# Projections with their bias in extra columns, values in plain fp32, and scores that start fourteen heads behind the maxima

## The chip, the cores and the metric

One Trainium2 chip runs the same program on its 8 cores, each core on two of the 16 batch rows. There is no exchange between cores. The time is the device time in microseconds (us) of the slowest core.

## The reference

Two residual layers on `x` of 16 x 256 x 256. The first is an attention of 16 heads of 16 columns; queries come from a second sequence `seq2`, keys and values from `x` (masked by length), and one more key and value per query comes from `seq2` itself:

```python
query = seq2 + b_self
key = jnp.concatenate([seq1 + b_prev, seq2 + b_self], 1)
value = jnp.concatenate([seq1, seq2], 1)
q, k, v = query @ Wq + bq, key @ Wk + bk, value @ Wv + bv       # split in 16 heads
score_prev = einsum(q, k[:l1]) * SCALE                          # SCALE = 1/4, -inf where masked
score_self = (q * k[l1:]).sum(-1) * SCALE
weights = softmax(concatenate([score_prev, score_self], -1))
x = x + (weights[..., :-1] @ v[:l1] + weights[..., -1:] * v[l1:]) @ Wo + bo
```

The second layer gates `x`, runs 16 decaying sums over time, blends them, multiplies by a GELU of a projection, projects once more and normalises. The change leaves it alone, apart from where its small constants are prepared.

## The kernel before

Everything is written out by hand: each engine has one list of instructions in a fixed order, and semaphores tie the lists together. A core holds its two batch rows (b = 0 and 1) in SBUF. PSUM is eight banks in four pairs, `m_bank`, `s_bank`, `o_bank` and `x_bank`. The list `uses` gives every product its bank and says whose reading frees it; `bank(name, b)` waits for that.

**Front.** SP loads the weights and rows. To keep precision at the fp32r rate, each operand is cut in two: `cut` (VectorE) masks the low bits, `cut_copy` (ScalarE) copies the top part to fp32r, `rest` (VectorE, or GpSimd for wk and wv) subtracts to get the remainder. `split_product` (L390) is then three matmuls for each block, twelve for one projection. There are five kinds: q, k, ks (the self key), vs and vp (self and key values), each for two batch rows. `bias_product` (L372, eight plain fp32 records of one or two columns) projects `b_self` and `b_prev`, once for wq and once for wk; VectorE adds these to `bq` and `bk`. `keep_warm` (L411) is a matmul on constants whose result nobody reads.

**Parts.** ScalarE adds the bias to q and k (L708). Each is then taken apart in three bf16 parts: ScalarE rounds (`q_high`, L714), VectorE subtracts (`middle`, L912), ScalarE rounds again, VectorE subtracts again (`lower`, L917). DMAs of SP (and GpSimd for one part) lay the parts out by head in `q_stack` and `k_stack` (`stack_parts`, L302), with rows for the mask and for minus the maximum.

**Heads.** For each of 32 heads (two batch rows of 16) TensorE computes the scores once for the row maximum (`max_scores`, L446, in an `m_bank`), VectorE reduces them (`maximum`, L941). After eight heads `top_parts` takes the maxima apart in three bf16 parts, TensorE transposes them (`top_rows`, L455), ScalarE copies them (L739) and SP writes them into `q_stack` (`stack_max`, L338). Then `scores` (L466, in an `s_bank`) computes the scores again with the maximum subtracted, ScalarE takes `exp` (`weights`, L753), and `values` (L479) multiplies four heads at a time with v. All 16 maxima of batch row 0 are done first, then those of row 1 beside the scores of row 0, then the scores of row 1 beside the steps that follow row 0's attention (sums, output projection, hidden, input gate).

**Tail.** From the last `values` on comes the second layer for both batch rows.

## Time and profile before

| | us |
|---|---|
| median of 3 runs | 126.13 (124.94 to 126.97) |
| the profiled execution | 125.37 |
| its span, slowest core (3) | 123.6 |
| spans of the 8 cores | 121.6 to 123.6 |
| busy in the span: PE / VectorE / ScalarE / GpSimd | 106.6 / 82.8 / 52.6 / 40.1 |

The span runs from the first to the last instruction of a core; 125.37 less 123.6 leaves 1.77 us around it. Busy time of PE counts a matmul from its start to a modelled end, so matmuls that follow each other overlap. PE steps are read from start to start.

### The profile page before, as it was taken

What the parts mean: (1) busy time and instruction counts of PE and PEld (TensorE: products, weight loads), DVE (VectorE), ACT (ScalarE), POOL (GpSimd) and SP (SyncE); (2) the same over time, 40 slices, a digit from 0 to 9 for tenths busy, and PEclk for the clock granted to TensorE, in tenths of its full rate; (3) what the DMA queues carried; (4) which work ended last, traced back from release to release, by engine and by line L of the source; (5) the groups of instructions that cost most, each with busy time, mean ns of one, the idle gap of its engine ahead of it and who ended that gap; (6) DMA issues with size and microseconds to landing.
All of it is one profiled execution on the core that took longest, in us unless ns stands there. A gap on an engine that the chain in (4) does not pass through costs nothing.

```text
span 123.6 us, 1987 instructions; the slowest of 8 cores (121.6 to 123.6 us)
## 1 busy us (share of the span) xinstructions
PE 106.6 (86%) x701; PEld 76.9 (62%) x701; DVE 82.8 (67%) x186; ACT 52.6 (43%) x106; POOL 40.1 (32%) x57
## 2 busy tenths in 40 slices
PE   5899999996867979996899898797999999899830
PEld 1469999983622435452675465576779988798410
DVE  2389937519799897986685992156997266709671
ACT  4144686692651047784767541637311212020200
POOL 6427406000341003000039920008364828541120
PEclk9999999999995599999999999999999999999997
DMA  3894037877785000000000000000000000000202
GB/s 59 192 325 103 15 92 227 257 213 211 185 290 191 4 5 0 7 0 4 5 4 0 0 5 0 0 0 0 0 0 5 3 3 0 0 0 0 85 0 85
DMA packets 6905, 7.95 MB, mean 64 GB/s; under 512 B 1486, under 2 KB 4880, under 8 KB 6896
## 3 DMA queue, kind: packets, MB, share of 16 engines
q1 hardware_dynamic: 6688, 7.44, 21.1%
q0 software_dynamic: 208, 0.40, 1.2%
q8 instruction: 5, 0.08, 0.3%
q14 instruction: 4, 0.03, 0.1%
HBM read 4.03 MB, written 0.52 MB: 37 GB/s over the span
## 4 chain that ended last, share of the span: by engine, by line
PE 59%; DVE 15%; issue 10%; POOL 5%; DMA 3%; ACT 3%; POOLq 1%; DVEq 0%; SPq 0%; ACTq 0%
PE x_bank L390 8%; PE o_bank L479 7%; PE o_bank L372 6%; DVE row_max L941 6%; PE x_bank L372 6%; PE m_bank L446 5%; PE s_bank L466 5%; POOL qk_room L1325 4%; DMA soma_room<-in_wq 3%; PE m_bank L523 3%; PE m_bank L390 2%; PE s_bank L390 2%; PE o_bank L411 2%; DVE qf L1001 2%; PE m_bank L372 2%
## 5 line engine op out<-in xcount | busy, mean ns | idle before, releaser
L753 ACT ACTIVATE probs<-s_bank 128x512 f32<-128x512 f32 x32 | 18.4, 597 | 16.7 <-PE s_bank L466 16.4
L941 DVE TENSOR_REDUCE row_max<-m_bank 128x2 f32<-128x512 f32 x32 | 21.2, 688 | 6.2 <-PE m_bank L446 6.1
L446 PE MATMUL m_bank<-k_stack,q_stack 97*128 97x256 bf16 x64 | 14.1, 307 | 4.1 <-DVE row_max L941 3.5
L446 PEld LDWEIGHTS m_bank<-k_stack,q_stack 97*128 97x128 bf16 x64 | 4.7, 103 | 12.9 <-DVE row_max L941 10.6
L466 PE MATMUL s_bank<-q_stack,k_stack 100*128 100x256 bf16 x64 | 11.7, 274 | 0.9 <-ACT probs L753 0.7
L479 PE MATMUL o_bank<-probs,v_ones 128*32 128x256 f32 x128 | 8.6, 385 | 1.6 <-ACT probs L753 1.6
L1316 POOL TENSOR_TENSOR state_in<-far_in,mod_n 128x512 f32<-128x512 f32 (+1 forms) x4 | 4.6, 1168 | 12.0 <-DVE mod_n L1015 12.0
L466 PEld LDWEIGHTS s_bank<-q_stack,k_stack 100*128 100x128 bf16 x64 | 5.4, 99 | 4.6 <-ACT probs L753 2.9
L1325 POOL TENSOR_TENSOR qk_room<-qk_room 128x448 f32<-128x448 f32 (+2 forms) x6 | 5.9, 978 | 7.1 <-DVE qk_room L1044 7.0
L411 PE MATMUL o_bank<-warm 128*128 128x512 bf16 x18 | 6.9, 545 | 1.4 <-DVE warm L1104 1.4
L1325 POOL TENSOR_TENSOR qk_room<-qk_room,v_self 128x384 f32<-128x384 f32 (+3 forms) x8 | 5.9, 743 | 2.6 <-DVE v_self L1044 1.4
L479 PEld LDWEIGHTS o_bank<-probs,v_ones 128*32 128x32 f32 x128 | 3.3, 109 | 4.8 <-ACT probs L753 2.8
L411 PE MATMUL s_bank<-warm 128*128 128x512 bf16 x13 | 6.3, 485 | 0.0
L1334 POOL TENSOR_SCALAR soma_room<-blend,pow_col 128x256 f32<-128x256 f32 x2 | 1.1, 554 | 15.7 <-DVE blend L1176 15.7
L1306 POOL TENSOR_TENSOR self_pv<-v_self,self_p 128x512 f32<-128x512 f32 x2 | 2.5, 1242 | 9.4 <-issue 9.4
L1295 POOL TENSOR_TENSOR far_in<-consts,sp 128x768 f32<-128x768 f32 x1 | 1.5, 1491 | 12.0 <-DVE sp L1148 12.0
L411 PEld LDWEIGHTS o_bank<-warm 128*128 128x128 bf16 x18 | 2.2, 134 | 4.3 <-issue 2.2
L1001 DVE TENSOR_TENSOR_SCAN qf<-sp_u,x1t 128x256 f32<-128x256 f32 x4 | 4.7, 1210 | 0.0
L1329 POOL TENSOR_TENSOR rstd<-var_eps,minus_half 128x2 f32<-128x2 f32 x2 | 1.4, 706 | 8.7 <-DVE var_eps L1086 8.7
L1026 DVE SCALAR_TENSOR_TENSOR kf<-qf,x1t 128x512 f32<-128x512 f32 x2 | 1.6, 824 | 3.8 <-ACT qf L800 3.8
L703 ACT ACTIVATE x_top<-x_bits 128x512 fp32r<-128x512 f32 x4 | 2.5, 630 | 3.3 <-DVE x_bits L898 3.3
L975 DVE TENSOR_TENSOR den<-s_bank,self_p 128x16 f32<-128x16 f32 x2 | 0.3, 170 | 4.9 <-PE s_bank L488 4.9
(297 smaller groups left out, 282.0 us busy)
## 6 DMA issues: line engine op xcount, KB each, us to landing
q_stack<-qk_room SPq DMA_DIRECT2D x12, 128.0 KB, 2.9
k_stack<-qk_room SPq DMA_DIRECT2D x9, 128.0 KB, 2.4
x2t<-in_x2t SPq DMA_DIRECT2D x2, 256.0 KB, 5.5
xt<-in_xt SPq DMA_DIRECT2D x2, 256.0 KB, 6.1
wg<-in_wg SPq DMA_DIRECT2D x1, 512.0 KB
out<-result SPq DMA_DIRECT2D x2, 256.0 KB, 2.0
k_stack<-qk_room POOLq DMA_DIRECT2D x3, 128.0 KB, 3.3
soma_room<-in_wq SPq DMA_DIRECT2D x1, 256.0 KB, 3.9
```

Source lines behind the costliest of these rows:

```text
L372: ins = mm(dst, lhs(k), rhs(k), start=(k == (kbs[0] if first is None else first)), stop=(k == (kbs[-1] if last_of is None else last_of)))
L390: last = mm(dst[:, E * n:E * n + E], x[:, k, blk(n)], y[:, k, :], start=(k == 0 and i == 0), stop=(k == NB - 1 and i == 2))
L411: mm(dst[:, :], warm[:, 0:P], warm[:, :], start=True, stop=True)
L446: last = mm(dst[:, T * t:T * t + T], q_stack[b][rows, slot(h), blk(t)], k_stack[b][rows, slot(h), :], start=True, stop=True)
L466: last = mm(dst[:, T * k:T * k + T], k_stack[b][rows, slot(h), blk(k)], q_stack[b][rows, slot(h), :], start=True, stop=True)
L479: last = mm(dst[32 * j:32 * j + 32, T * (g % 2):T * (g % 2) + T], v_ones[b][:, k, h, :], probs[:, h % 8, k, :], start=(k == 0), stop=(k == ...
L523: last = mm(dst[:, T * e:T * e + T], wg[:, k, blk(e)], x1t[b][:, k, :] if k < NB else ctx_t[:, k - NB, :], start=(k == 0), stop=(k == 2 * ...
L753: fn(probs[:, h % 8, :, :], halves(bank_of[f"a{h}", b]), ACT.Exp).then_inc(probs_ready.sem, 1)
L941: v.reduce_max(row_max[b][:, :, h], halves(bank_of[f"m{h}", b]), AX.X).then_inc(max_ready.sem, 1)
L1001: last = v.tensor_tensor_scan(ctx_t[:, c, :], sp_u[:, 0:1].to_broadcast([P, T]), x1t[b][:, c, :], 0.0, ALU.mult, ALU.add)
L1316: last = g.tensor_tensor(state_in[:, lo:hi, :], far_in[:, lo:hi, :], mod_n[:, k, :].unsqueeze(1).to_broadcast([P, hi - lo, D]), ALU.mult)
L1325: g.tensor_tensor(rows, rows, near_p[n % len(near_p)][:, :, 0:CH - n], ALU.add).then_inc(near_added.sem, 1)
```

## The change

The weights `Wk`, `Wq` and all rows are still cut in two; `Wv` isn't. What moves:

- The rows are loaded with two more columns that hold `b_self` or `b_prev`, 258 in place of 256. For b = 0, q, k and ks are products of 258 columns, so that the projected shift comes out in column 256 of the bank, and VectorE adds it to `bq` or `bk` (`bias_of`). The two `bias_product` calls are gone; 14 `keep_warm` stand ahead of the first product in place of 7 and 5; no `keep_warm` is left among the heads.
- ScalarE makes the top bf16 part straight from PSUM with the bias (`high`), VectorE makes the residual straight from PSUM (`middle`, one `scalar_tensor_tensor` per block). A whole q is still written (`whole_q`), a whole k is not. `SCALE` moves from q into the scale of `exp`.
- vs and vp are plain fp32 matmuls of the whole rows and the whole `Wv`. They and ks of b = 1 are done in quarters, one behind each maximum.
- The maxima of both batch rows are one run of 32 heads, and `scores` runs 14 heads behind. From head 9 to 17 of the scores three banks go round, the third is an `x_bank`. `values` is done in halves.
- ScalarE issues the DMA of the maxima. SP loads five of the last weights earlier and four later. VectorE, ScalarE and GpSimd prepare the small constants (softplus, blend softmax, powers) earlier; GpSimd takes the `rest` of wq, two of the `lower` and two multiplications from VectorE.

```diff
-DVE_BIAS, DVE_EXP, DVE_BLEND, DVE_NEAR, DVE_DONE = 6, 11, 16, 22, 24
+DVE_TAUS, DVE_LOG, DVE_SOFT, DVE_EXP, DVE_BLEND, DVE_NEAR, DVE_DONE = 2, 3, 8, 10, 15, 16, 18
...
-WARM, WARM_LATER = 7, 5
+LAG = 14
+THREE = range(9, 18)
+TX = T + 2
+WARM = 14
...
+        three = s_bank + [x_bank[1]]
+        uses += [(f"a{s % H}", s // H, three[s % 3] if s in THREE else s_bank[s % 2], (probs_ready, s // H, s % H + 1))
+                 for s in range(B * H)]
...
+            def natural(name, done, b, rows, weights, ts=range(NB), ks=range(NB)):
+
+                for t in ts:
+                    dst = bank(name, b) if t == 0 and 0 in ks else bank_of[name, b]
+                    last = product(dst[:, E * t:E * t + E], lambda k: rows[:, k, blk(t)], lambda k: weights[:, k, :],
+                                   ks, 0, NB - 1)
+                    if t == NB - 1 and NB - 1 in ks:
+                        last.then_inc(done.sem, 1)
...
+            def by_block(name, done, b, weights, rows, each_block, es=range(NB), ks=range(NB)):
+
+                for e in es:
+                    if b == 0:
+                        dst = bank(f"{name}{e}", b)[:, 0:TX]
+                    else:
+                        dst = (bank(name, b) if e == 0 and 0 in ks else bank_of[name, b])[:, T * e:T * e + T]
+                    n = TX if b == 0 else T
+                    split_product(dst, done, [lambda k, p=p: p[:, k, blk(e)] for p in weights],
+                                  [lambda k, p=p: p[:, k, 0:n] for p in rows], ks, each_block or e == NB - 1)
...
+            after_max = {**quarters(0, ks_of, 1), **quarters(4, vs_of, 0), **quarters(8, vp_of, 0),
+                         **quarters(12, vs_of, 1), **quarters(18, vp_of, 1)}
...
+            for n in range(B * H + LAG):
+                if n >= LAG:
+                    s = n - LAG
+                    scores(s // H, s % H)
+                if n < B * H:
+                    max_scores(n // H, n % H)
...
+            def high(part, name, made, done, bias, b, es=range(NB)):
+
+                for e in es:
+                    if b == 0:
+                        act.wait_ge(biases_made, e + 1 + (NB if name == "k" else 0))
+                    wait(act, made, b, e + 1 if b == 0 else NB)
+                    fn(part[b][0][:, e, :], block_of(name, b, e), ACT.Identity, bias=bias[:, e:e + 1])\
+                        .then_inc(done.sem, 1)
...
+                dst = q_stack[b][TOP_ROW:TOP_ROW + NPARTS, :, :].rearrange("r (h e) t -> r h e t", e=NB)[:, :, e, :]
+                act.dma_start(dst, top_t[b][:, e, :]).then_inc(max_stacked[e][b], 16)
...
-            act.wait_ge(set_dve, 2)
+            act.wait_ge(set_dve, DVE_TAUS)
             fn(sp_u[:, :], sp_t[:, :], ACT.Exp).then_inc(set_act, 1)
+            act.wait_ge(set_dve, DVE_LOG)
+            fn(sp_t[:, :], sp_u[:, :], ACT.Ln).then_inc(set_act, 1)
+            act.wait_ge(set_dve, DVE_SOFT)
+            fn(sp_u[:, 0:1], sp[:, D + 1:D + 2], ACT.Exp, scale=-1.0).then_inc(set_act, 1)
...
+            def bias_of(bias, name, made, source, e):
+
+                wait(dve, made, 0, e + 1)
+                v.tensor_tensor(bias[:, e:e + 1], bank_of[f"{name}{e}", 0][:, T:T + 1],
+                                cols[:, COLS[source] + e:COLS[source] + e + 1], ALU.add).then_inc(biases_made, 1)
...
+                for e in es:
+                    wait(dve, high, b, e + 1 if b == 0 else NB)
+                    v.scalar_tensor_tensor(res[:, e, :], block_of(name, b, e), bias[:, e:e + 1], part[b][0][:, e, :],
+                                           ALU.add, ALU.subtract).then_inc(res_made.sem, 1)
...
+            blend_maximum()
+            self_products(0)
+            middle_q(1)
+            blend_softmax()
+            for n in range(B * H):
+                maximum(n // H, n % H)
+                if n == 1:
+                    middle_k(1)
+                if n == 5:
+                    self_products(1)
```

How the lists of the engines change at three places. First TensorE's start, before (`cols` and `soma_room` hold the shift and Wq, `warm` the constants):

```order
1 L411 MATMUL o_bank<-warm 128x512 x7
2 L372 MATMUL o_bank<-cols,soma_room 128x1 x4
3 L411 MATMUL o_bank<-warm 128x512 x5
4 L390 MATMUL x_bank<-x_rest,wq_top 128x256
5 L390 MATMUL x_bank<-x_top,wq_rest 128x256
```

and changed:

```order
1 L420 MATMUL o_bank<-warm 128x512 x14
2 L390 MATMUL x_bank<-x_rest,wq_top 128x258
3 L390 MATMUL x_bank<-x_top,wq_rest 128x258
```

The bias product between the two runs of `warm` is gone, and the first product has 258 columns.

Second, VectorE from the remainder of the first rows of x to the first self product, before:

```order
9 L903 TENSOR_TENSOR x_rest0<-xt0,x_bits 128x512
10 L1119 TENSOR_TENSOR bias_q<-o_bank0,cols 128x2
11 L1120 TENSOR_SCALAR bias_q<-bias_q 128x2
12 L898 TENSOR_SCALAR x2_bits<-x2t1 128x512
13 L903 TENSOR_TENSOR x2_rest1<-x2t1,x2_bits 128x512
14 L898 TENSOR_SCALAR x_bits<-xt1 128x512
15 L903 TENSOR_TENSOR x_rest1<-xt1,x_bits 128x512
16 L898 TENSOR_SCALAR temporal<-gate_room 128x512
```

and changed (`self_pv` and `attn` hold the residuals of q and k, `x_bank` and `s_bank` their products):

```order
11 L931 TENSOR_TENSOR x2_rest0<-x2t0,x2_bits 128x516
12 L926 TENSOR_SCALAR o_t<-mixed 128x512
13 L936 TENSOR_TENSOR bias_q<-x_bank0,cols 128x1
14 L926 TENSOR_SCALAR x_bits<-xt0 128x516
15 L931 TENSOR_TENSOR x_rest0<-xt0,x_bits 128x516
16 L936 TENSOR_TENSOR bias_q<-x_bank1,cols 128x1
17 L945 SCALAR_TENSOR_TENSOR self_pv<-x_bank0,bias_q,qk_room0 128x256
18 L945 SCALAR_TENSOR_TENSOR self_pv<-x_bank1,bias_q,qk_room0 128x256
19 L936 TENSOR_TENSOR bias_kp<-s_bank0,cols 128x1
20 L926 TENSOR_SCALAR x2_bits<-x2t1 128x516
21 L936 TENSOR_TENSOR bias_kp<-s_bank1,cols 128x1
22 L945 SCALAR_TENSOR_TENSOR attn<-s_bank0,bias_kp,qk_room0 128x256
```

The cuts of batch row 1 now stand behind work that waits for the products of batch row 0.

Third, TensorE among the heads, before, in the middle of batch row 0's maxima (L446 is the maximum's product, L455 the transpose of the maxima):

```order
145 L446 MATMUL m_bank<-k_stack,q_stack 128x256 x2
146 L411 MATMUL s_bank<-warm 128x512
147 L446 MATMUL m_bank<-k_stack,q_stack 128x256 x2
148 L455 MATMUL x_bank<-ident_b,top_part 24x128 x2
149 L446 MATMUL m_bank<-k_stack,q_stack 128x256 x2
```

and changed, where the scores (L495) come in (L475 is the maximum's product, L381 a quarter of the values):

```order
96 L475 MATMUL m_bank<-k_stack,q_stack 128x256 x2
97 L381 MATMUL x_bank<-gate_room,x2t 128x256
98 L459 MATMUL x_bank<-head_of,self_prod 128x8 x4
99 L475 MATMUL m_bank<-k_stack,q_stack 128x256 x2
100 L381 MATMUL x_bank<-gate_room,x2t 128x256
101 L495 MATMUL s_bank<-q_stack,k_stack 128x256 x2
102 L475 MATMUL m_bank<-k_stack,q_stack 128x256 x2
103 L381 MATMUL x_bank<-gate_room,x2t 128x256
```

A quarter of the values stands where a `warm` stood, and the scores of head 0 stand ahead of the 15th maximum instead of behind all 16 of batch row 0.

## Rows read from the trace of the kernel before

**Rows 1.** Chain that ended last, in order of time: start us, us, what

```profile
1.17 3.91 DMA soma_room<-in_wq
...
5.21 1.84 PE o_bank L372 x8
...
9.21 2.56 PE x_bank L390 x12
11.77 1.50 PE o_bank L372 x8
...
24.06 2.93 PE x_bank L390 x24
...
77.30 1.11 PE o_bank L479 x16
```

**Rows 2.** Stretches of the span: length, busy us (instructions) by engine, granted clock

```profile
27.26:44.46 17.20, 13.50 (x71) 6.73 (x70) 15.41 (x31) 5.25 (x13) 2.99 (x2) 0.80 0.57 166
44.46:57.15 12.69, 11.64 (x110) 5.98 (x110) 10.49 (x27) 9.09 (x19) 1.06 (x1) 1.00 0.01 3
57.15:78.41 21.26, 18.91 (x164) 11.87 (x164) 14.33 (x37) 11.20 (x23) 8.23 (x13) 1.00 0.01 2
78.41:123.60 45.19, 37.34 (x210) 30.71 (x210) 27.25 (x64) 11.47 (x25) 17.72 (x20) 0.98 0.03 12
```

**Rows 3.** Timeline, VectorE's row maxima: first, four in a row, last

```profile
27.26 0.69 DVE L941 TENSOR_REDUCE row_max<-m_bank 128x2 f32<-128x512 f32 x1 [2.50 <-PE m_bank L446]
...
34.45 2.49 DVE L941 TENSOR_REDUCE row_max<-m_bank 128x2 f32<-128x512 f32 x4
...
56.45 0.69 DVE L941 TENSOR_REDUCE row_max<-m_bank 128x2 f32<-128x512 f32 x1 [0.97 <-PE m_bank L446]
```

**Rows 4.** Timeline, VectorE's cuts of x2 and x, and GpSimd's remainder of wk

```profile
6.68 0.43 DVE L898 TENSOR_SCALAR x_bits<-x2t 128x512 int32<-128x512 int32 x1 [0.35 <-DMA x2t<-in_x2t]
...
8.39 1.27 POOL L1282 TENSOR_TENSOR wk_rest<-mixed,o_t 128x512 fp32r<-128x512 f32 x1 [3.57 <-DVE o_t L898]
8.45 1.49 DVE L898 TENSOR_SCALAR x_bits<-xt 128x512 int32<-128x512 int32 x1 [0.22 <-DMA xt<-in_xt]
```

**Rows 5.** Groups by line and shape: busy us, mean ns of one, idle before

```profile
L903 DVE TENSOR_TENSOR x_rest<-x2t,x_bits 128x512 fp32r<-128x512 f32 x2 | 1.4, 691 | 0.1
...
L935 DVE SCALAR_TENSOR_TENSOR self_prod<-s_bank,bias_ks,qf 128x256 f32<-128x256 f32 x2 | 0.9, 479 | 0.0
...
L953 DVE CAST top_part<-top 128x16 bf16<-128x16 f32 x4 | 0.7, 174 | 0.1
...
L753 ACT ACTIVATE probs<-s_bank 128x512 f32<-128x512 f32 x32 | 18.4, 597 | 16.7 <-PE s_bank L466 16.4
L703 ACT ACTIVATE x_top<-x_bits 128x512 fp32r<-128x512 f32 x4 | 2.5, 630 | 3.3 <-DVE x_bits L898 3.3
```

**Rows 6.** Timeline of SP, six and one DMA issues; page part 6, time to landing

```profile
16.02 3.80 SPq L302 DMA_DIRECT2D q_stack<-qk_room  x6
...
40.12 0.81 SPq L338 DMA_DIRECT2D q_stack<-top_t  x1
...
q_stack<-qk_room SPq DMA_DIRECT2D x12, 128.0 KB, 2.9
```

**Rows 7.** Timeline of ScalarE: a change of table and the logarithm behind it

```profile
26.50 1.28 ACT L834 ACT_TABLE_LOAD   x1
27.79 0.22 ACT L834 ACTIVATE sp_t<-sp_u 128x18 f32<-128x18 f32 x1
```

**Rows 8.** Stretches of one us around the low granted clock, columns as in rows 2

```profile
34.00:35.00 1.00, 0.00 (x0) 0.00 (x0) 0.97 (x2) 0.55 (x4) 0.37 (x1) 1.00 0.90 287
37.00:38.00 1.00, 1.00 (x4) 0.28 (x3) 0.93 (x4) 0.00 (x0) 0.57 (x1) 0.50 0.91 272
42.00:43.00 1.00, 1.00 (x4) 0.41 (x3) 0.83 (x2) 0.00 (x0) 0.00 (x0) 0.50 0.00 0
```

**Rows 9.** Timeline of TensorE: a plain fp32 projection

```profile
66.98 1.99 PE L372 MATMUL x_bank<-qk_room,wo 128*128 128x256 f32 x8
```

More of the change, by code:

```diff
@@ L109, in build @@
         ident = sb("ident", [P, P])
+        wq_parts, wk_parts, wv_parts = ([sb(f"w{n}_{part}", [P, NB, E], F32R) for part in ("top", "rest")]
+                                        for n in "qkv")
         head_of = sb("head_of", [P, H // NB])
@@ L137, in col @@
             return cols[:, at:at + 1]
-        xt, x2t = each("xt", [P, NB, T]), each("x2t", [P, NB, T])
-        x_parts, x2_parts = ([[sb(f"{n}_{part}{b}", [P, NB, T], F32R) for part in ("top", "rest")] for b in range(B)]
+        xt_room, x2t_room = each("xt", [P, NB, TX]), each("x2t", [P, NB, TX])
+        xt, x2t = ([room[:, :, 0:T] for room in rooms] for rooms in (xt_room, x2t_room))
+        x_parts, x2_parts = ([[sb(f"{n}_{part}{b}", [P, NB, TX], F32R) for part in ("top", "rest")] for b in range(B)]
                              for n in ("x", "x2"))
-        x_bits, x2_bits = sb("x_bits", [P, NB, T]), sb("x2_bits", [P, NB, T])
+        x_bits_room, x2_bits_room = sb("x_bits", [P, NB, TX]), sb("x2_bits", [P, NB, TX])
+        x_bits, x2_bits = x_bits_room[:, :, 0:T], x2_bits_room[:, :, 0:T]
         qf, kf = each("qf", [P, NB, T]), each("kf", [P, NB, T])
@@ L252, in build @@
+        for b, four in ((0, m_bank + x_bank[::-1]), (1, s_bank + o_bank)):
             later = [("on0", num_chain, 2), ("on1", num_chain, 4), ("at", attn_t_ready, 1), ("wo", x1_ready, 1),
@@ L558, in from_states @@
             def from_states(b):
+                pe.wait_ge(set_pool, POOL_PREPARED)
                 dst = bank("yt", b)
@@ L646, in output_bias @@
                 last.then_inc(set_pe, 1)
-            values(0, 3)
-            between = {1: [lambda: top_rows(1, 1)], 2: [lambda: sums_natural(0)], 3: [blend_rows], 4: [output_bias],
-                       7: [lambda: attended(0)], 9: [lambda: attention_out(0)],
-                       12: [lambda: hidden(0)], 14: [lambda: input_gate(0)]}
-            for h in range(H):
-                scores(1, h)
-                if h >= 5 and h % 4 == 1:
-                    values(1, h // 4 - 1)
-                for stage in between.get(h, ()):
-                    stage()
@@ L658, in _, with quarters @@
-            values(1, 3)
+            pe.wait_ge(set_dve, 1)
+            for _ in range(WARM):
+                keep_warm(o_bank[1])
+            pe.wait_ge(wq_copied, 1)
+            pe.wait_ge(wq_rested, 1)
+            q_of(0)
+            pe.wait_ge(wk_copied, 1)
+            pe.wait_ge(wk_rested, 1)
+            k_of(0)
+            ks_of(0)
+            q_of(1)
+            k_of(1)
+            pe.wait_ge(loaded_ident, 48)
+            self_of(0)
+            def quarters(first, product_of, b):
+                return {first + NB * n + k: (product_of, b, (n,), (k,)) for n in range(NB) for k in range(NB)}
@@ new lines, in _ @@
+            for n in range(B * H + LAG):
[4 more added lines that the diff above has]
+                    max_scores(n // H, n % H)
+                    if n == 4:
+                        pe.wait_ge(loaded_wv, 16)
+                    if n in after_max:
+                        product_of, b, ns, ks = after_max[n]
+                        product_of(b, ns, ks)
+                    if n == 9:
+                        top_rows(0, 0)
+                    if n == 12:
+                        self_of(1)
+                if n >= LAG:
+                    if s >= 5 and s % 4 in (1, 2):
+                        values((s // 4 - 1) // 4, (s // 4 - 1) % 4, s % 4 - 1)
+                    for stage in after_score.get(s, ()):
+                        stage()
@@ L660, in _ @@
+            for k in range(NB):
+                values(1, 3, k)
             sums_natural(1)
@@ L933, in self_products @@
                     wait(dve, pe_self, b - 1, 1)
+                if b == 0:
+                    for e in range(NB):
+                        v.tensor_tensor(bias_ks[:, e:e + 1], block_of("ks", 0, e, TX)[:, T:T + 1],
+                                        cols[:, COLS["bk"] + e:COLS["bk"] + e + 1], ALU.add).then_inc(biases_made, 1)
+                    dve.wait_ge(biases_made, 3 * NB)
                 for e in range(NB):
-                    last = v.scalar_tensor_tensor(self_prod[:, e, :], halves(bank_of["ks", b])[:, e, :],
+                    last = v.scalar_tensor_tensor(self_prod[:, e, :], block_of("ks", b, e),
                                                   bias_ks[:, e:e + 1], qf[b][:, e, :], ALU.add, ALU.mult)
```

452 lines of the change are left out of this document (197 added, 255 removed).

## Prediction

> **What bounds the kernel now.** I read the chain of waits first, then the busy times of the stretches between the marks that it gives, then the timeline around each mark. The chain starts with the load of wq, until 5.08; then TensorE has 1.84 us of bias product for wq, later 1.50 us for wk, and between them the q product at 9.21 [rows 1]. The first row maximum starts on VectorE at 27.26, the last one ends at 56.45 + 0.69 = 57.15 [rows 3], the last product with the values ends at 77.30 + 1.11 = 78.41 [rows 1], and a tail of 45.19 follows [rows 2]. So the span of 123.6 falls into a front of 27.26, a run of maxima of 29.89, a stretch C of 21.26 and the tail.
>
> What the reader should see in them: in the first part of the run, up to 44.46, VectorE is busy 15.41 of 17.20 us and TensorE idles; in the second TensorE is busy 11.64 of 12.69, VectorE 10.49; in C TensorE is busy 18.91 of 21.26 [rows 2]. The bound changes from stage to stage, and each engine has slack where another has none. The change mixes these stages, so I sum it stage by stage.
>
> **The front: where the first row maximum lands.** TensorE loses both bias products, 3.34 us of chain [rows 1]. That is not the gain, as the new order makes VectorE and ScalarE the late ones; I walk them.
> - The load of x2 sets the cut at 6.68 [rows 4], as before. GpSimd now takes wq's remainder, from about 5.65 for 1.27 us as for wk. Beside such an operation VectorE's cut took 1.49 instead of 0.43 and ended 0.28 after GpSimd [rows 4], so this one ends at about 7.2. Remainder 0.69 on VectorE beside the copy 0.63 on ScalarE [rows 5]: q starts at 8.0.
> - VectorE: cut of wk until 8.4. `bias_of` waits for half of q. A split matmul takes 2.56 / 12 = 0.213 us at the lower clock level of 1.2 GHz, 2.93 / 24 = 0.122 at the upper of 2.4 [rows 1]; the 14 `keep_warm` run without a gap ahead of q, so I take the upper: half of q is there at 8.9. GpSimd issues two DMAs of constants (0.6 each, as on SP [rows 6]) ahead of wk's remainder, which ends at 9.7; the cut of x waits for it and ends at 10.0, its remainder at 10.7. Then a bias, two q residuals of 0.44 (two `self_prod` of this form overlap to 0.88, 0.479 each [rows 5]) with a top part on ScalarE between (256 columns, I take 0.45, below the 0.63 for 512 [rows 5]): 11.8. Bias of k, cut of the next x2, bias: 12.65. The k residuals wait for ScalarE (two top parts and a rounding of q): 13.95. Remainder, two `lower`, a cut and a remainder, 4 x 0.69 + 0.43 with gaps: 17.3. ScalarE writes the whole q until 18.1, self products take 1.3 (19.4), q residuals of b = 1 wait for their top parts (20.65), the blend softmax of five small operations takes 1.1: **21.8** for the first row maximum.
> - TensorE meanwhile needs 1.47 for a product of twelve: k at 10.75, ks behind it, q of b = 1 at 14.75, k at 17.35, self scores until 20.2. The first maximum's product is done at 20.5, hidden. At the lower level it is done at 22.5, 0.7 after VectorE.
> - SP: ahead of the last part stand two rows of constants and eight issues, no load; it is issued at 17.5 (six issues take 3.80) and lands by 20.4 (2.9) [rows 6]. This is hidden by 1.4 us; what it is late beyond that is lost.
>
> 21.8 against 27.26: **-5.5**. Bounds: VectorE's own work without any wait ends at 19.2 (-8.1); with twice the waits that I found it ends at 25 (-2.3). I take the walk.
>
> **The run of 32 maxima.** One maximum costs VectorE 2.49 / 4 = 0.62 at most, 0.60 from start to start [rows 3]. Heads 0 to 13 run without scores: 14 x 0.60, residuals of k 0.9 and self products 0.9 (four operations like `self_prod` [rows 5]), one `top_parts` of six operations at 0.19 with their gaps (174 ns [rows 5]), 1.15: 11.4. TensorE beside it needs 0.24 for the maximum, and 0.37 for a quarter of ks or 1.72 / 4 = 0.43 for a quarter of values (eight records of the fp32 projection take 1.99 with a modelled end [rows 9], some 1.72 from start to start), about 9.8 in all: covered by VectorE's 11.4; without that cover each quarter costs its 0.4. Plain fp32 costs TensorE 0.3 a projection more than split, and saves VectorE, ScalarE and GpSimd the cut, copy and remainder of wv. The first scores wait for the first maxima: transposes, a copy and a DMA that takes 0.81 to issue and up to 2.9 to land [rows 6]; I charge 0.8.
>
> Heads 14 to 31 (18 steps) have scores beside maxima. TensorE: 18 x 0.44, seven halves of values 3.7, four quarters 1.7, transposes 0.4: 13.7. VectorE: 18 x 0.60 and two `top_parts`: 13.1. ScalarE: 18 `exp` at 0.55 (597 ns less their overlap [rows 5]), three copies, two copies of maxima with an issue of 0.7 behind each: 14.0. Before, the same mix took 12.69 where the busiest engine worked 11.64 [rows 2], a factor 1.09, which gives 15.4. The run takes 11.4 + 0.8 + 15.4 = 27.6 against 29.89: **-2.3**. Bounds: VectorE's 24.5 with no wait (-5.4), and 31 if the 1.1 to 1.7 of quarters come on top of the old length (+1.1).
>
> **Stretch C.** Two scores more lie ahead of the last maximum than before; of the 18.91 on TensorE [rows 2], half a group of values (0.5) and one head's scores (0.22) are gone: 18.2. Of its idle 2.35 I keep 0.4, the wait for the last `exp`; the others (values waiting for `exp`, sums waiting for values) get some heads of room. 18.6 against 21.26: **-2.6**, between -3.1 (no idle) and 0. Late next could be the near weights, a chain over GpSimd and VectorE from the blend rows on, which stand at head 5 instead of 3 of batch row 1; VectorE, busy 14.33 in C before [rows 2], has 4.3 left in 18.6, and if it doesn't do, the 2.6 are lost again. The tail is the same code: 45.19, cost 0.
>
> **Sum.** 5.5 + 2.3 + 2.6 = 10.4 off the profiled execution's 125.4: 115.0. The median of the runs is 126.1, 0.8 above that execution, within the runs' spread of 2 us; I stay with **115.0**.
>
> **A rule weighed against the trace.** The change puts a logarithm between two exponentials at the very start, two changes of ScalarE's table ahead of wq's copy. In the trace a change took 1.28 us, and the logarithm started 0.01 behind it [rows 7]. So the logarithm ends at 4.5, before wq lands at 5.08 [rows 1], and the second change at 5.8, before x2 does: free. The Trainium skill, "ScalarE: Activation LUTs", section "What ACT_TABLE_LOAD costs", gives the same 1283 ns and adds some 1380 ns of drain to each change; an estimate by it would start q at about 10 and give 117. The rows show no such drain.
>
> **Rivals.**
> - *The clock falls among the heads.* Before, the granted clock was 1.00 in a microsecond without any matmul, then 0.50, the 1.2 GHz level, at 37 and still at 42 [rows 8]; a mean of 0.80 over 17.20 us [rows 2] is 6.9 us at that level. The fillers that stood there are gone, and between the first heads TensorE will idle. At the lower level a head costs TensorE 0.43 + 0.64 to 0.86 against VectorE's 0.60, so 6.9 us of it lose about 3.3, of which before paid up to 1.8 itself (VectorE's idle time there [rows 2]). Two such stretches on the slowest core: 118.5. Against it: the quarters fill the 0.6 us of a head.
> - *ScalarE becomes the bound* of the 18 mixed steps: its 14.0 is the largest of the three sums, and each DMA issue blocks the `exp` behind it. If the run takes 31 instead of 27.6: 118.4.
> - *The front's waits add up*, the first row maximum at 25: 118.2. For it: every link goes through three engines. Against: residuals from PSUM save two passes of ScalarE.
> - *Each table change holds ScalarE twice its 1.28* [rows 7]: 2.6 more ahead of wq's copy, 0.6 of it covered, q at 10: 117. The trace is against it. The skill's rule above would do this.
> - *Slower than before:* the clock stays at its lower level through run and C, for want of fillers. Their work on TensorE, 9.8 + 13.7 + 18.2 = 41.7, has 4.5 us of room in my 46.2; then every two us at the lower level lose one. From some 30 us on it eats the gain; with 35 it is 128. Against it: 6.9 us was all of it before.
>
> **How the numbers follow.** Chances: forecast 0.60, clock 0.13, ScalarE 0.12, front 0.08, table 0.03, slower 0.04. The forecast's own range is 111 to 118, from mixing the stages' bounds (all at once would be 108.8 and 124.2). The range 110.4 to 119.9 takes in the first four rivals; it leaves out the slower case and the ends of the others, some 0.15. A change of 2%, to 123.6 or 128.7, is about what a measurement of this kernel can tell from none. Faster by more 0.93, within 0.03 (all upper bounds together), slower 0.04.
>
> **What would show it.** Right: q's first matmul at 8.0 with steps of 0.12; first row maximum at 21 to 23, last one ending near 49.4; 18 to 19 us from there to the last product with values; 45 in the tail. Wrong: steps of 0.21 beyond 12 us, a granted clock of 0.50 over more than 7 us after 20, scores that wait for the DMA of the maxima by more than 1 us at heads 0, 8, 16 or 24, a matmul of 258 columns that takes more than one of 256, or a tail that grows as near weights come late.

## The result and the profile after

| | before | after |
|---|---|---|
| median of the runs, us | 125.64 (124.94 to 126.97) | 120.88 (119.81 to 122.09) |
| profiled execution, us | 125.37 | 119.81 |
| span of its slowest core, us | 123.6 (core 3) | 118.0 (core 4) |

The ratio is 0.961, with a 95% interval of 0.950 to 0.972: faster, but by 4.8 us and not by the 11.1 from 126.1 to the forecast 115.0, and 1.0 beyond the upper end of its range. The profiled execution gained 5.6; the other executions of the changed kernel are 1.0 to 2.3 us above it. In some executions a die runs slower at a lower granted clock: the ratios leave these out, the medians of the time keep them.

The stretches of [rows 2] on core 4, with the run of maxima as one (length; busy us and instructions of TensorE, its weight loads, VectorE, ScalarE and GpSimd; granted clock, DMA share, GB/s):

```profile
22.89:54.10 31.21, 28.51 (x214) 17.55 (x212) 25.47 (x54) 15.37 (x30) 5.62 (x6) 0.95 0.37 102
54.10:73.15 19.05, 18.01 (x152) 10.85 (x150) 11.71 (x28) 9.74 (x19) 8.06 (x13) 1.00 0.01 2
73.15:118.00 44.85, 37.17 (x210) 30.72 (x210) 27.36 (x64) 11.46 (x25) 17.53 (x20) 0.98 0.04 13
```

The first maximum comes 4.4 us earlier than in [rows 3], stretch C is 2.2 shorter, the tail 0.3. But the run of maxima, which was to fall from 29.89 to 27.6, grew to 31.2: this is where the gain went. In it TensorE is busy 28.51 of 31.21 us and VectorE 25.47.

On core 0, at the upper clock level throughout the run, the run is split where the first scores come in:

```profile
22.50:34.00 11.50, 9.81 (x67) 7.31 (x67) 10.54 (x24) 3.46 (x7) 4.91 (x6) 1.00 0.76 186
34.00:52.90 18.90, 17.21 (x148) 9.09 (x146) 14.75 (x31) 12.29 (x24) 1.06 (x1) 1.00 0.21 58
```

Heads 0 to 13 take 11.5 (forecast 11.4 + 0.8), and VectorE is busy 10.54 in them. The 18 mixed steps take 18.9 where I had 15.4, and TensorE is busy 17.21 in them where I had charged 13.7. ScalarE is busy 12.29. The timeline of TensorE in some of these steps (L495 scores, L475 maxima, L508 half a group of values; in brackets its idle time and what ended it):

```profile
37.27 0.39 PE L495 MATMUL s_bank<-q_stack,k_stack 100*128 100x256 bf16 x2 [0.30 <-ACT probs L773]
...
39.43 0.39 PE L475 MATMUL m_bank<-k_stack,q_stack 97*128 97x256 bf16 x2 [0.70 <-DVE row_max L982]
...
43.64 0.39 PE L495 MATMUL s_bank<-q_stack,k_stack 100*128 100x256 bf16 x2 [0.20 <-DMA q_stack<-top_t]
...
44.72 0.39 PE L495 MATMUL s_bank<-q_stack,k_stack 100*128 100x256 bf16 x2 [0.47 <-ACT probs L773]
...
46.06 0.38 PE L475 MATMUL m_bank<-k_stack,q_stack 97*128 97x256 bf16 x2
46.38 0.64 PE L508 MATMUL o_bank<-probs,v_ones 128*32 128x256 f32 x8
46.95 0.39 PE L495 MATMUL x_bank<-q_stack,k_stack 100*128 100x256 bf16 x2
47.18 0.38 PE L475 MATMUL m_bank<-k_stack,q_stack 97*128 97x256 bf16 x2
47.40 0.38 PE L495 MATMUL s_bank<-q_stack,k_stack 100*128 100x256 bf16 x2
```

Waits of 1.7 us in all, three for another engine and one for a DMA. Beside them the steps are full: from start to start, a maximum's product takes 0.32 ahead of an fp32 product (46.06) and 0.22 ahead of a bf16 one (47.18), half a group of values 0.57 (46.38).

VectorE and GpSimd at the wait of 0.70 on core 0:

```profile
37.53 1.03 DVE L1002 CAST top_part<-top_res 128x16 bf16<-128x16 f32 x1
```

```profile
37.47 1.06 POOL L1349 TENSOR_TENSOR self_pv<-v_self,self_p 128x512 f32<-128x512 f32 x1 [8.69 <-ACT self_p L764]
```

A cast of 16 columns takes 1.03 us beside GpSimd's product; the same form took 0.174 in [rows 5]. The row maximum behind it is late, and TensorE waits for the bank that it frees.

The front on core 4: TensorE's first product of a maximum, VectorE's last operation ahead of it, SP's last issues for the stacks of q and k, the page's part 6, and the chain ahead of that product:

```profile
22.41 0.38 PE L475 MATMUL m_bank<-k_stack,q_stack 97*128 97x256 bf16 x2 [1.73 <-DMA q_stack<-qk_room]
```

```profile
21.29 0.29 DVE L1203 COPY blend<-blend_t 128x256 f32<-128x256 f32 x1
```

```profile
17.11 0.60 SPq L327 DMA_DIRECT2D q_stack<-qk_room  x1
17.76 0.93 SPq L327 DMA_DIRECT2D k_stack<-qk_room  x1
...
q_stack<-qk_room SPq DMA_DIRECT2D x12, 128.0 KB, 4.5
k_stack<-qk_room SPq DMA_DIRECT2D x9, 128.0 KB, 3.6
```

```profile
17.11 4.62 DMA q_stack<-qk_room
21.73 0.68 issue
```

VectorE's list ends at 21.58, 0.2 from the walked 21.8. TensorE waits 1.73 us for the stacks. The profile puts this wait down to q's, but q's last part has landed at 21.73, 0.68 ahead of the product. The last part to be issued is k's, at 17.76 (I had 17.5 for the last part); by the trace's semaphores it lands at 22.32, 4.6 us later and not the 2.9 of [rows 6], and the product starts 0.09 behind it, on all eight cores alike. And behind this wait the clock falls (stretches of one us, core 4):

```profile
22.00:23.00 1.00, 0.59 (x6) 0.57 (x7) 0.11 (x1) 0.89 (x3) 1.00 (x2) 1.00 1.13 112
24.00:25.00 1.00, 1.00 (x7) 0.84 (x6) 1.00 (x4) 0.00 (x1) 0.21 (x1) 0.50 1.01 377
26.00:27.00 1.00, 1.00 (x5) 0.63 (x4) 0.85 (x2) 0.36 (x1) 1.00 (x2) 0.50 1.16 236
```

About 3 us at the 1.2 GHz level on cores 2 to 5, whose heads 0 to 13 take 12.2 to 12.3; cores 0, 1, 6 and 7 stay at 2.4 GHz and take 11.5.

### The profile page after: what moved, and what is told of

Same layout as the page of the kernel before. It is cut to its first block, busy times and chain, and to the rows that moved or that the text cites. A ratio compares the mean times of both kernels' runs of the same rounds, so it can differ in the third digit from the quotient of the medians.

```text
span 118.0 us, 1903 instructions; the slowest of 8 cores (116.1 to 118.0 us)
## 1 busy us (share of the span) xinstructions
PE 99.1 (84%) x658; PEld 69.9 (59%) x658; DVE 79.2 (67%) x186; ACT 51.7 (44%) x105; POOL 44.7 (38%) x65
## 4 chain that ended last, share of the span: by engine, by line
PE 57%; DVE 14%; DMA 10%; issue 8%; ACT 5%; SPq 2%; POOLq 1%; POOL 1%; DVEq 0%
PE x_bank L381 7%; PE o_bank L508 7%; PE m_bank L475 5%; PE s_bank L495 5%; PE o_bank L381 5%; DMA x2t<-in_x2t 5%; DMA q_stack<-qk_room 4%; PE m_bank L381 4%; DVE row_max L982 3%; PE m_bank L553 3%; PE o_bank L553 3%; PE s_bank L381 2%; DMA q_stack<-top_t 2%; PE o_bank L390 2%; ACT probs L773 2%
## 5 line engine op out<-in xcount | busy, mean ns | idle before, releaser
L773 ACT ACTIVATE probs<-s_bank 128x512 f32<-128x512 f32 x29 | 16.9, 598 | 10.6 <-PE s_bank L495 9.7
L475 PE MATMUL m_bank<-k_stack,q_stack 97*128 97x256 bf16 x64 | 13.0, 286 | 2.9 <-DMA q_stack<-qk_room 1.7
L495 PE MATMUL s_bank<-q_stack,k_stack 100*128 100x256 bf16 x58 | 10.7, 275 | 1.2 <-ACT probs L773 1.0
L508 PE MATMUL o_bank<-probs,v_ones 128*32 128x256 f32 x128 | 10.0, 390 | 0.7 <-ACT probs L773 0.7
L475 PEld LDWEIGHTS m_bank<-k_stack,q_stack 97*128 97x128 bf16 x64 | 5.6, 103 | 6.2 <-DVE row_max L982 2.5
L495 PEld LDWEIGHTS s_bank<-q_stack,k_stack 100*128 100x128 bf16 x58 | 4.5, 99 | 6.7 <-ACT probs L773 3.0
L381 PE MATMUL x_bank<-gate_room,x2t 128*128 128x256 f32 x16 | 5.2, 411 | 0.0
L508 PEld LDWEIGHTS o_bank<-probs,v_ones 128*32 128x32 f32 x128 | 2.6, 108 | 4.3 <-issue 2.8
L1040 DVE TENSOR_TENSOR_SCAN qf<-sp_u,x1t 128x256 f32<-128x256 f32 x4 | 3.9, 1025 | 0.0
L390 PE MATMUL s_bank<-x_rest,wk_top 128*128 128x258 f32 (+1 forms) x8 | 2.4, 302 | 1.8 <-DVE x_rest L931 1.1
L718 ACT ACTIVATE x_top<-x_bits 128x516 fp32r<-128x516 f32 x4 | 2.5, 632 | 2.7 <-DVE x_bits L926 2.7
```

The costliest lines, as they stand in the source:

```text
L381: ins = mm(dst, lhs(k), rhs(k), start=(k == (kbs[0] if first is None else first)), stop=(k == (kbs[-1] if last_of is None else last_of)))
L390: last = mm(dst, x(k), y(k), start=(k == 0 and i == 0), stop=(k == NB - 1 and i == 2))
L475: last = mm(dst[:, T * t:T * t + T], q_stack[b][rows, slot(h), blk(t)], k_stack[b][rows, slot(h), :], start=True, stop=True)
L495: last = mm(dst[:, T * k:T * k + T], k_stack[b][rows, slot(h), blk(k)], q_stack[b][rows, slot(h), :], start=True, stop=True)
L508: last = mm(dst[32 * j:32 * j + 32, T * (g % 2):T * (g % 2) + T], v_ones[b][:, k, h, :], probs[:, h % 8, k, :], start=(k == 0), stop=(k == ...
L773: fn(probs[:, h % 8, :, :], halves(bank_of[f"a{h}", b]), ACT.Exp, scale=SCALE).then_inc(probs_ready.sem, 1)
```

## Experiments

Two theories for the mixed steps. **TensorE's list:** it is dearer than charged and bounds them. **Waits:** round trips to VectorE, ScalarE and the maxima's DMA bound them. The table gives, for the profiled execution, the median over the 8 cores of: start of the first maximum; from there to the first load of a score's operand; from there to the end of the last maximum (the mixed steps); from there to the start of the last product with the values (C, which in the forecast runs to that product's end, 0.4 later); and the span. Within one kernel the mixed steps and C agree to 0.1 us between cores (0.3 in e6) unless the clock falls, so 0.3 us can be read here. The tail is 45.3 in all of them, 45.6 before and with split values.

| kernel | first max | heads 0-13 | mixed | C | span | time | ratio to before, 95% |
|---|---|---|---|---|---|---|---|
| before | 26.60 | 15.70 | 13.29 | 20.81 | 122.2 | 125.64 | |
| after | 22.25 | 11.85 | 18.89 | 18.61 | 116.75 | 120.88 | 0.961, 0.950 to 0.972 |
| e1 filler, mixed steps | 22.45 | 12.20 | 21.69 | 18.61 | 120.2 | 122.89 | 0.977, 0.972 to 0.982 |
| e2 filler, heads 0-13 | 22.60 | 13.35 | 18.89 | 18.61 | 119.0 | 122.25 | 0.972, 0.965 to 0.980 |
| e3 values in the gap | 22.60 | 11.10 | 18.09 | 18.61 | 116.05 | 119.58 | 0.948, 0.941 to 0.954 |
| e4 self weights later | | | 18.09 | 18.61 | | 119.65 | 0.948, 0.940 to 0.955 |
| e5 = e3 + e4 | 22.85 | 11.10 | 17.49 | 18.61 | 115.45 | 119.01 | 0.945, 0.941 to 0.949 |
| e6 loads later | 22.00 | 12.85 | 18.74 | 18.61 | 118.35 | 121.14 | 0.960, 0.956 to 0.964 |
| e7 values split | 22.40 | 12.00 | 18.49 | 18.61 | 117.15 | 120.54 | 0.957, 0.952 to 0.962 |
| e8 = e5 + maxima earlier | 22.75 | 11.15 | 16.89 | 18.61 | 114.65 | 117.18 | 0.931, 0.928 to 0.934 |
| e9 q's stack alone | 21.80 | 12.40 | 18.74 | 18.61 | 117.1 | 119.96 | 0.956, 0.949 to 0.962 |
| e10 = e8 + e9 + GpSimd | 22.75 | 11.40 | 16.89 | 18.61 | 114.85 | 118.50 | 0.944, 0.935 to 0.952 |
| e11 two banks | 22.60 | 12.20 | 18.59 | 18.61 | 117.35 | 120.51 | 0.956, 0.947 to 0.964 |
| e12 = e8 + maxima by SP | 22.35 | 11.05 | 16.89 | 18.61 | 114.25 | 116.57 | 0.930, 0.924 to 0.936 |
| e13 = e12 + whole groups | 22.85 | 11.05 | 16.79 | 18.21 | 114.35 | 117.08 | 0.931, 0.927 to 0.936 |
| e14 = e12 + copy earlier | 22.80 | 11.00 | 17.09 | 18.61 | 114.8 | 117.46 | 0.937, 0.932 to 0.942 |
| e15 = e13 + e14 | 22.65 | 11.00 | 16.99 | 18.21 | 114.15 | 117.05 | 0.932, 0.928 to 0.937 |

(before and after from the first comparison; before's scores start two heads later in the run, so its columns 2 and 3 divide elsewhere. e4's profiled execution is its longest, 120.69, so only its mixed steps and C are given, which agree on all cores.)

**e1 and e2: TensorE's work doubled up.** In `max_scores`, for heads from 14 on (e1) or below 14 (e2):

```diff
                 dst = bank(f"m{h}", b)
+                if H * b + h >= LAG:
+                    keep_warm(dst)
```

> The changed kernel with one more matmul of 512 bf16 columns on TensorE (a filler that takes 0.22 us at the upper clock level) ahead of the maximum's product in each of the 18 heads from 14 on; nothing is left out. Theory TensorE (its in-order list carries more work in the 18 mixed steps than was charged, 16 of 18.7 us): 18 x 0.22 = 4.0 us more, less what falls into its waits (1.7 on core 0), so +2.5 to +4, 123.4 to 125 us. Theory waits (the steps are set by round trips to ScalarE, VectorE and the DMA of the maxima): the fillers fit into the waits, +0 to +1.2. Theory ScalarE (the forecast's rival): +0 to +0.5.

> The same filler ahead of the maximum's product of heads 0 to 13 instead, 14 x 0.22 = 3.1 us of TensorE; nothing is left out. Theory TensorE only in the mixed steps (VectorE sets heads 0 to 13, 11.5 us on core 0 against 11.4 forecast): +0 to +0.8. Theory that TensorE sets the whole run of maxima: +2.5 to +3.1. If the lower clock stretch at 24 to 26.7 on the slowest core is for want of work on TensorE, it disappears here, and the slowest core gains up to 0.5.

e1: 2.80 of the 3.96 us of fillers come through, so TensorE's list bounds most of the mixed steps; on core 0 its waits shrink from 1.7 to 1.2 us. The time, +2.0, lies between the two ranges; the mixed steps decide. The theory of waits alone, and ScalarE as the bound, are out. The filler goes into the maximum's own bank and so lengthens that round trip too; e3 and e7, which change other products, confirm the reading. e2: on core 0, at the upper clock level, heads 0 to 13 take 12.9 instead of 11.5, so 1.4 of 3.1 come through, more than I expected: these heads are close to TensorE's bound too. The lower level does not go away with more work behind the wait (core 1 takes 14.2 at a mean granted clock of 0.88).

**e3: work moved into the gap.**

```diff
             self_of(0)
+            pe.wait_ge(loaded_wv, 16)
+            vs_of(0)
...
-        **quarters(4, vs_of, 0), **quarters(8, vp_of, 0), **quarters(12, vs_of, 1), **quarters(18, vp_of, 1)}
+        **quarters(4, vp_of, 0), **quarters(8, vs_of, 1), **quarters(14, vp_of, 1)}
```

ScalarE's copy of the self values of row 1 moves up with them.

> The four quarters of the self values of batch row 0 stand behind the self scores, in TensorE's 1.7 us of idle time ahead of the first maximum; the other quarters move up (key values of row 0 at heads 4 to 7, self values of row 1 at 8 to 11, key values of row 1 at 14 to 17), so that the mixed steps carry four quarters and not six. Nothing is left out. Theory TensorE: 2 x 0.43 less in the mixed steps, -0.9, 120.0 us; first maximum where it was, since 4 x 0.43 fit into the gap. Theory waits: 0. Theory clock: the cores with a lower stretch behind the gap lose it, and gain another 0.5.

Mixed steps -0.80. The two quarters are 2 x 0.43 = 0.86; on core 0 TensorE is busy 1.4 less (15.85), in part as the other quarters no longer stand ahead of halves of values, and a wait of 0.30 for an exponential is gone. But the score of head 8 now waits 1.09 for the maxima's DMA instead of 0.20, which takes a part of this back. Heads 0 to 13 are at 11.1 on all eight cores: no core has the lower clock there any more (core 4 has it at 44 to 48 us, and its mixed steps take 19.6; three cores have it at 8 to 13, in the front). Core 1 over the same microseconds:

```profile
22.00:23.00 1.00, 1.00 (x6) 0.79 (x5) 0.25 (x1) 1.00 (x4) 0.73 (x1) 1.00 1.29 90
24.00:25.00 1.00, 1.00 (x11) 0.81 (x10) 1.00 (x3) 0.00 (x0) 0.88 (x1) 1.00 0.91 367
26.00:27.00 1.00, 0.77 (x5) 0.58 (x6) 1.00 (x3) 1.00 (x3) 0.62 (x1) 1.00 1.12 219
```

**e4: GpSimd's product away from the cast.** On ScalarE, `self_weights(0)` goes from `if h == 2` to `if h == 7`, behind `key_values(1)`.

> The exponentials of the self weights of batch row 0 go from behind head 2 to behind head 7 on ScalarE, so GpSimd's product self_pv no longer runs beside the cast of 16 columns on VectorE that took 1.02 us instead of 0.16 and behind which TensorE waited 0.70 for a bank of maxima. Nothing is left out. Theory that this wait counts: the cast takes 0.16 to 0.2 and the last maximum comes 0.7 earlier, 120.2 us. Rival: TensorE meets its next wait (exponentials, DMA of the maxima) as much earlier and waits longer there: 0 to -0.2.

Mixed steps -0.80: TensorE's wait of 0.70 for a row maximum is gone, its other waits stay. The cast and GpSimd's product, now apart, on core 2:

```profile
37.48 0.16 DVE L1001 CAST top_part<-top_res 128x16 bf16<-128x16 f32 x1
```

```profile
43.42 1.06 POOL L1348 TENSOR_TENSOR self_pv<-v_self,self_p 128x512 f32<-128x512 f32 x1 [14.69 <-ACT self_p L764]
```

So the cast waited for GpSimd. The Trainium skill, "Trainium Architecture — The Big Picture", section "What this means for kernel authors", says that VectorE and GpSimd share a port pair under an exclusive lock; 1.03 beside 1.06, and 0.16 apart, agree with that.

**e5 and e8: both, then the maxima one head earlier** (in `after_score` and on ScalarE, `top_rows(0, 1)` and `top_copy(0, 1)` from 5 to 4).

> The two edits of the last runs together: self values of row 0 in the gap ahead of the first maximum, and the exponentials of the self weights behind head 7. Each alone took 0.80 us from the 18 mixed steps (18.89 to 18.09, median of the cores), the first one 0.75 from heads 0 to 13. Theory TensorE plus its one wait on VectorE: both add up, mixed steps 17.3, 118.5 us. Rival: the score of head 8 then waits for the DMA of the maxima (1.1 us already with the first edit on core 0), and the second gain is lost there: mixed steps 18.0.

> As the kernel with both edits, and the transposes and the copy with the DMA of the second half of row 0's maxima one head of scores earlier (behind head 4 instead of 5). Nothing is left out. If the score of head 8 waits for that DMA once the other waits are gone, the mixed steps get up to 0.8 shorter than in the kernel with both edits; if it doesn't wait there, nothing changes.

e5: -1.40 of 1.60, nearly additive on six cores. On cores 1 and 7 the mixed steps took 18.9 to 19.0, for on all cores the score of head 8 now waits for the maxima, and on these two the clock fell behind that wait (core 1, where the ellipsis skips three microseconds):

```profile
42.30 0.39 PE L495 MATMUL s_bank<-q_stack,k_stack 100*128 100x256 bf16 x2 [1.01 <-DMA q_stack<-top_t]
```

```profile
41.00:42.00 1.00, 0.29 (x3) 0.01 (x1) 0.67 (x1) 1.00 (x3) 0.00 (x0) 1.00 0.05 12
...
45.00:46.00 1.00, 1.00 (x11) 0.25 (x9) 0.78 (x4) 0.60 (x1) 0.00 (x0) 0.50 0.00 0
46.00:47.00 1.00, 1.00 (x11) 0.40 (x4) 0.52 (x3) 0.00 (x0) 0.00 (x0) 0.50 0.00 0
```

e8 takes the wait away: 16.9 on every core. A wait of 1 us cost 0.6 itself and 1.4 more where the clock followed.

**e6, e9 and e10: the landing of q's last part.** e6 moves `loads_rest[:5]` behind the stacks of row 1. e9 puts `sp_eng.wait_ge(q_stacked[0], 16 * len(PARTS))` ahead of them. e10 is e8 with e9's wait, and k's middle part issued by GpSimd.

> The changed kernel with the five loads of late weights (wo to wg) on SP's queue moved from ahead of the stacks of batch row 1 to behind them. Nothing is left out. The last part of q's stack took 4.6 us from issue to landing where I had charged 2.9, and the first product of a maximum waited 1.7 us for it. Theory contention: the loads issued at 18.7 to 21.4 took the DMA engines from it; without them it lands by 20.5, VectorE's own list (21.6) is what is late, and the first maximum starts at 21.3 to 21.7 on the median core instead of 22.25. Rival: its own queue, whose stack issues ahead of it are still being moved, sets the landing: 22.2 as before.

> The changed kernel, where SP waits until q's whole stack of batch row 0 has landed before it issues the five late loads and the stacks of row 1, so that nothing of SP's is issued while the last part of q is moved. Nothing is left out. With the loads merely moved behind the stacks of row 1, the stacks came earlier in their place and the landing stayed. Theory contention: q's last part lands by 20.0 to 20.5, 3 us after its issue, VectorE's list (21.1 to 21.5) is then late, first maximum at 21.3 to 21.6 on the median core instead of 22.25, and 0.7 less in the time if the stacks of row 1, now issued from 20.5 on, aren't late at head 16. Rival: what lies ahead of it in its own queue sets the landing: still 20.7 to 22.4.

> The best kernel so far (both edits and the earlier maxima), with that wait on SP, and with the two DMAs of k's middle part issued by GpSimd, which is idle there, so that SP issues q's last part as soon as VectorE has made it, at 16.0 and not at 17.1. Nothing is left out. TensorE's gap is filled there with the self values until about 21.7. If either cures the landing, the first maximum comes at 21.6 to 22.0 instead of 22.75 and the time is 116.3; if the landing doesn't set the first maximum there, 117.2.

These three were aimed at q's last part; k's, issued right behind it, is the one that TensorE waits for longest. e6: k's lands at 20.8 to 23.0, no earlier than before (20.6 to 22.3). e9: with none of the loads issued until q's stack has landed, k's still lands at 21.0 to 21.7, so contention from what is issued later explains 0.5 us of the median at most. That what lies in flight ahead of it takes most of the time is argued (on core 4 of e9 the DMA engines are busy 0.86 to 1.06 of each microsecond from 17 to 20, without the loads), not tested. On that core k's part is issued at 16.98 and lands at 21.11; the product behind it:

```profile
21.20 0.38 PE L476 MATMUL m_bank<-k_stack,q_stack 97*128 97x256 bf16 x2 [0.94 <-DMA q_stack<-qk_room]
```

e10 moves k's landing 0.6 earlier than in e8 (median of the cores), and the first maximum not at all: once the gap is filled, TensorE has its own work until then. What holds the landing was not taken apart further.

**e7: the values split again.** `natural` with three fp32r products for one fp32, `cut` on VectorE behind `blend_softmax`, `cut_copy` on ScalarE, `rest` on GpSimd.

> The changed kernel with the values as split products again (three fp32r matmuls instead of one fp32 in each half quarter, with a cut, a copy and a remainder of Wv on VectorE, ScalarE and GpSimd at 21.6 to 25.5, where these three idle or are not late). Nothing is left out. A fp32 quarter takes TensorE 0.43, three fp32r steps 0.35. Theory TensorE: six quarters in the mixed steps give 6 x 0.08 = 0.5 back, 18.4 instead of 18.89, and heads 0 to 13 up to 0.3, 120.2 us. Rival, the plain form is the cheaper one as a whole: VectorE's and GpSimd's extra work delays the first maximum or the lower part of k, and the time stays or grows, 121 to 122.

Mixed steps -0.40 as TensorE's list says, tail +0.3, time the same within the intervals. Plain fp32 for the values costs as much as it saves.

**e11: without the third bank** (`THREE = range(0)`).

> One part of the change undone alone: scores 9 to 17 use the two score banks, without the third. Nothing is left out. Theory TensorE: with its list as the bound, the third bank gives little, mixed steps 18.9 to 19.5. Theory waits: each score waits for the exponential of the score two ahead (0.22 of product, then 0.6 of exponential with its latency), which with a step of 0.78 to 1.11 costs up to 0.3 in a step without values: mixed steps 19.5 to 21, 121.5 to 123 us.

18.59 against 18.89: the third bank brings nothing here, if anything it costs 0.3. That too speaks against waits as the main bound.

**e12 to e15: what is left.** e12 lets SP issue the maxima's DMA; e13 does `values` as a whole group at `s % 4 == 1`; e14 has `key_values(1)` behind head 5 and `self_weights(0)` behind 9.

> The best kernel so far, with the DMA of the maxima issued by SP, as before the change, and not by ScalarE, where an issue of 0.73 us stands between two exponentials. Nothing is left out. There TensorE's only wait left in the mixed steps is one of 1.0 us for an exponential behind that copy and issue. Theory that ScalarE's issue makes it: mixed steps 16.2 instead of 16.9, 116.5 us. Rival: SP's issue and the semaphore on the way there cost the DMA as much, and the score of head 8 waits for it: 16.9 or more.

> As the kernel with the maxima sent by SP, and each group of products with the values in one piece of 16 matmuls in one head's step, as before the change, and not in two halves of 8 in two steps. Nothing is left out. In the changed kernel a half takes 0.57 us from start to start, and the product ahead of it 0.31 instead of 0.22, so two halves cost 1.32; a whole group took 1.00 + 0.09 before. Theory forms (TensorE's list is dearer than its matmuls' sum because it changes more often between fp32 and bf16 products): three groups in the mixed steps give 0.7 back (16.2 instead of 16.9), four in stretch C 0.9 (17.7 instead of 18.6), 115.0 us. Rival: the longer pieces hold up maxima and scores, and VectorE or ScalarE run dry behind them: no gain or a loss in either stretch.

> As the kernel with the maxima sent by SP, and ScalarE's copy of the key values of row 1 two heads earlier (behind head 5), its exponentials of the self weights two later (behind head 9). Nothing is left out. There both stood ahead of the exponential of head 7, for which TensorE waited 0.96 us. Theory that this is the last large wait of the mixed steps: 16.1 to 16.3 instead of 16.9, 115.9 us. Rival: the next wait takes its place: 16.7 or more.

> Both edits on top of the kernel with the maxima sent by SP. Nothing is left out. If the two causes are separate they add up: mixed steps 15.5, stretch C 17.7, 114.3 us. If whole groups run into the exponentials anyway: no better than the better of the two.

e12's mixed steps stay at 16.9: the wait for an exponential is as long without ScalarE's issue (core 3):

```profile
42.03 0.39 PE L503 MATMUL s_bank<-q_stack,k_stack 100*128 100x256 bf16 x2 [0.96 <-ACT probs L778]
```

e14 halves that wait, but another comes in, and the mixed steps take 17.1 (core 6):

```profile
42.02 0.39 PE L503 MATMUL s_bank<-q_stack,k_stack 100*128 100x256 bf16 x2 [0.47 <-ACT probs L778]
45.47 0.39 PE L483 MATMUL m_bank<-k_stack,q_stack 97*128 97x256 bf16 x2 [0.39 <-DVE row_max L986]
```

That new wait comes from the second half of the edit itself: with the self weights behind head 9, GpSimd's product falls beside a small operation of VectorE again, which took 0.18 in e12:

```profile
43.40 0.99 DVE L995 TENSOR_TENSOR top<-row_max,self_score 128x16 f32<-128x16 f32 x1
```

```profile
43.30 1.06 POOL L1353 TENSOR_TENSOR self_pv<-v_self,self_p 128x512 f32<-128x512 f32 x1 [14.13 <-issue]
```

e15 has the same pair (0.99 beside 1.06) and a wait of 0.63 behind it. So e14 and e15 do not show what the earlier copy alone would give; that was not run.

In e13 a whole group takes 1.00 (core 6), where two halves took 2 x 0.57:

```profile
38.43 0.38 PE L483 MATMUL m_bank<-k_stack,q_stack 97*128 97x256 bf16 x2
38.74 1.07 PE L516 MATMUL o_bank<-probs,v_ones 128*32 128x256 f32 x16
39.74 0.39 PE L503 MATMUL s_bank<-q_stack,k_stack 100*128 100x256 bf16 x2
```

Whole groups also move half a group from C into the mixed steps (64 of these products there instead of 56), so the two stretches are read as one, from the first load for a score to the start of the last product with the values (e12 on core 3, e13 on core 6):

```profile
33.37:68.86 35.49, 33.53 (x291) 19.36 (x292) 25.62 (x58) 21.41 (x42) 9.12 (x14) 1.00 0.11 32
33.94:68.92 34.98, 32.44 (x291) 20.26 (x292) 25.45 (x58) 21.15 (x42) 9.82 (x14) 1.00 0.11 32
```

For the same 291 products TensorE is busy 1.1 less, and 0.5 of it comes through; in e15 (busy 32.45) it is 0.3. In the mixed steps of e12 TensorE is busy 15.9 of 16.9 us, and the rest is the wait for an exponential; whether that wait can go without another in its place was not settled. Best is e12, 116.57, which does not differ from e8, e13 and e15 within the intervals.

## Why the prediction was right in direction and wrong in size

By its own sum, on the slowest core of the profile:

| term | forecast | measured | gap |
|---|---|---|---|
| first row maximum | 21.8 | 22.89 | +1.1 |
| heads 0 to 13 and the wait behind them | 12.2 | 12.3 | +0.1 |
| 18 mixed steps | 15.4 | 18.9 | +3.5 |
| stretch C | 18.6 | 19.05 | +0.5 |
| tail | 45.19 | 44.85 | -0.3 |

Together 4.8, which is 119.8 instead of 115.0. **The step that failed** is the sum for the 18 mixed steps, "TensorE: 18 x 0.44, seven halves of values 3.7, four quarters 1.7, transposes 0.4: 13.7", not the factor 1.09 put on it. From start to start and without its waits that list took 17.1 on core 0: scores and maxima 9.8 where 18 x 0.44 gave 7.9, six quarters 2.95 where four gave 1.7, the halves 3.9, the transposes 0.4. The waits are 1.7, by luck as much as the factor had left for them: which they would be was not foreseen. Where the 3.5 went, by the runs:
- Six quarters stand in these steps and not four (the last two of the self values of row 1 too): 0.86 by count, 0.80 in e3.
- GpSimd's `self_pv` fell beside the cast on VectorE, and TensorE waited: 0.80 in e4, 1.40 together with e3 in e5. The prediction named GpSimd's slowing of VectorE in the front and didn't look for it here.
- The DMA of the maxima for head 8, hidden behind these two: 0.6 between e5 and e8.
- The 1.5 between 16.9 and 15.4 is TensorE's list, 15.9 busy where I had 13.7, and 1 us of waits that e12 to e14 did not remove. Halved groups are a part of the list (e13: 1.1 less busy over the mixed steps and C, 0.5 of it in the length); for the rest, changes between bf16 and fp32 products at 0.1 each are argued from the steps, not tested.

The bounds of the run, VectorE's 24.5 and the quarters on top of the old length, 31, left out TensorE's whole list, which is 27.0 busy on core 0 and leaves next to nothing of the forecast 27.6 for waits; the 31.2 measured lies beyond both.

The +0.1 of heads 0 to 13 is luck: the 0.8 charged for a wait of the first scores did not come (11.5 on core 0, where TensorE has no wait ahead of them), and the lower clock cost the slowest core as much.

The front: VectorE's walk ended where it should (21.58 for 21.8), although q's first matmul came at 8.87 and not at 8.0 (x2 landed 0.4 later, and the cut beside GpSimd took 0.89); so the way from there was priced 1.1 too dear, and the match is luck in part. What failed is "lands by 20.4 (2.9)": 2.9 is the median of twelve transfers, while the last of the first six had taken 4.6 in the kernel before already (core 3, 19.23 to 23.81). The landing was not hidden by 1.4 us but late by about 1.

The rivals: the clock did fall among the heads, after TensorE's wait for that landing and not for want of fillers; it cost the slowest core 0.8 us of the 3.5 that I gave it. ScalarE, charged 14.0 in the mixed steps, is busy 12.3 and not the bound (e1). For the table changes, these rows of core 4:

```profile
3.46 1.28 ACT L834 ACT_TABLE_LOAD   x1
4.76 0.22 ACT L834 ACTIVATE sp_t<-sp_u 128x18 f32<-128x18 f32 x1
4.99 1.28 ACT L836 ACT_TABLE_LOAD   x1
6.29 0.20 ACT L836 ACTIVATE sp_u<-sp 128x1 f32<-128x1 f32 x1
```

Each change is 1.28 us with 0.02 behind it, no drain, and over before x2 lands at 7.07, as forecast. The drain that the Trainium skill adds to a change ("ScalarE: Activation LUTs", "What ACT_TABLE_LOAD costs") does not show here.

Stretch C fell by 2.2 of the 2.6, and its late-next risk, the near weights, did not come about; the tail did not grow.

## What to carry to other kernels

Sum each engine's whole list over the new stretch, counted from the order and with start-to-start steps that include the changes between product forms, before taking a factor from an old stretch with another mix. A gap of TensorE can cost twice, by itself and, on some cores, by the clock behind it: fill it with products that are needed later anyway. When one engine is busy nearly throughout, the rest of the gain is in the few waits that have a name (a cast beside GpSimd, a DMA issued a head too late); look after each edit whether it has brought one of them back, as e14 did. Price a transfer that is waited for by the one in its place, not by the median of its kind.
